# Expert weights loaded in pairs of chunks: one transfer of 1 MB in place of two of 512 KB

## The edit

GpSimd's twelve transfers a run become six. `raw_pair` covers two adjacent buffers, a transfer waits until both are free, and both chunks share one semaphore, on which ScalarE waits. The twelve chunks of the first run, which SyncE loads, are as before.

```diff
-        raw_loaded = [sem(f"raw_loaded{n}") for n in range(CHUNKS)]
+        raw_loaded = [sem(f"raw_loaded{n}") for n in range(CHUNKS // 2)]
...
-            def load_chunk(run_expert, c):
-                pool.dma_start(raw_chunk(c),
-                               l1_w[bass.ds(run_expert, 1), :, c * CH:(c + 1) * CH].rearrange("a p n -> p (a n)"))\
-                    .then_inc(raw_loaded[c], 16)
+            def raw_pair(c):
+
+                buf, at_chunk = (raw, c) if c < RING else (raw_late, c - RING)
+                return buf[:, at_chunk * CH:(at_chunk + 2) * CH]
+
+            def load_pair(run_expert, c):
+                pool.dma_start(raw_pair(c),
+                               l1_w[bass.ds(run_expert, 1), :, c * CH:(c + 2) * CH].rearrange("a p n -> p (a n)"))\
+                    .then_inc(raw_loaded[c // 2], 16)
...
-                for c in range(EARLY):
+                for c in range(0, RING, 2):
                     wait_converted(c, 0)
-                    load_chunk(expert, c)
+                    wait_converted(c + 1, 0)
+                    load_pair(expert, c)
                 load_bias(expert, BIAS)
                 pool.wait_ge(base_done, G * KD)
-                for c in range(EARLY, UG):
-                    wait_converted(c, 0)
-                    load_chunk(expert, c)
+                for c in range(RING, UG, 2):
+                    wait_converted(c + 1, 0)
+                    load_pair(expert, c)
...
-                        for c in range(UG):
+                        for c in range(0, UG, 2):
                             wait_converted(c, start)
-                            load_chunk(expert, c)
+                            wait_converted(c + 1, start)
+                            load_pair(expert, c)
                     expert = entry(pool, T_EXPERT, r, E - 1)
-                    for c in range(UG, CHUNKS):
-                        wait_converted(c, start_before)
-                        load_chunk(expert, c)
+                    for c in range(UG, CHUNKS, 2):
+                        wait_converted(c + 1, start_before)
+                        load_pair(expert, c)
...
-                    act.wait_ge(raw_loaded[c], run_before * 16 + 16)
+                    act.wait_ge(raw_loaded[c // 2], run_before * 16 + 16)
```

## The computation

```python
def _L0_cond_ref(x, w, W_base, b_base, As, Bs):
    out = jnp.einsum('btc,oc->bto', x, W_base) + b_base
    h = jnp.einsum('btc,erc->bter', x, As)
    lora = jnp.einsum('bter,eor,be->bto', h, Bs, w)
    return out + lora * SCALING

def _L1_cond_ref(x, opcode_onehot, W_up, b_up, W_gate, b_gate, W_down, b_down):
    expert = jnp.argmax(opcode_onehot, axis=-1)      # one expert of 8 for each sample
    up = jnp.einsum('bsd,bhd->bsh', x, W_up[expert]) + ...
    gate = jnp.einsum('bsd,bhd->bsh', x, W_gate[expert]) + ...
    hidden = jax.nn.silu(up) * gate
    return jnp.einsum('bsh,bdh->bsd', hidden, W_down[expert]) + ...

x = x + _L0_cond_ref(x, cond_8, ...)                 # x is 32 x 128 x 512, float32
x = x + _L1_cond_ref(x, cond_8, ...)                 # D = 512, H = 1024, E = 8
```

## Baseline

| | |
|---|---|
| median of 3 runs | 664.59 us (664.27 to 665.94) |
| the profiled execution: time / span | 664.68 us / 663.0 us |
| TensorE busy | 657.1 us (99%) |
| VectorE / ScalarE busy | 366.3 us (55%) / 299.7 us (45%) |
| GpSimd busy | 54.3 us (8%) |
| moved by DMA | 146.49 MB, mean 221 GB/s |
| granted TensorE clock | 1.0 of full speed |
| GpSimd's weight transfers | 84 of 512 KB: 42 to `raw` (median 5.7 us to landing), 42 to `raw_late` (8.8 us) |

### One profiled run, no edit

How to read it: one execution, slowest core, us unless ns; L and a number is a source line. 1 busy time by engine, 2 the same in 40 slices (tenths; PEclk the granted TensorE clock), 3 DMA queues, 4 the chain that set the end, 5 groups by cost and what they waited for, 6 DMA issues and landing times.

```text
span 663.0 us, 11227 instructions
## 1 busy us (share of the span) xinstructions
PE 657.1 (99%) x2888; PEld 541.3 (82%) x2888; DVE 366.3 (55%) x505; ACT 299.7 (45%) x434; POOL 54.3 (8%) x109
## 2 busy tenths in 40 slices
PE   8999999999999999999999999999999999999997
PEld 5888888888888888888888888888888888888886
DVE  4878887652257364736334636334748494635634
ACT  5222333322366354636334635335557574536533
POOL 0000000003002100200000300000303030100000
PEclk9999999999999999999999999999999999999999
DMA  8487988738968955786335885335889899743332
GB/s 284 126 253 247 306 268 267 214 122 256 335 219 273 304 179 177 259 287 190 111 111 174 277 278 172 111 111 191 288 274 369 293 355 327 250 154 117 105 119 86
DMA packets 79907, 146.49 MB, mean 221 GB/s; under 512 B 7185, under 2 KB 44818, under 8 KB 77970
## 3 DMA queue, kind: packets, MB, share of 16 engines
q1 hardware_dynamic: 60528, 82.73, 39.3%
q0 software_dynamic: 13888, 54.53, 24.6%
q10 hardware_dynamic: 5474, 9.06, 3.9%
HBM read 104.35 MB, written 41.94 MB: 221 GB/s over the span
## 4 chain that ended last, share of the span: by engine, by line
PE 98%; DMA 1%; SPq 0%; ACT 0%; DVE 0%; issue 0%
PE bank L990 33%; PE bank L992 33%; PE bank L991 33%; DMA l_raw<-l_w 1%; SPq L232 0%; DVE l_lo L765 0%; ACT l_hi L451 0%; SPq L229 0%; ACT row L557 0%
## 5 line engine op out<-in xcount | busy, mean ns | idle before, releaser
L514 ACT ACTIVATE bank<-bias 128x512 f32 (+1 forms) x128 | 76.6, 600 | 99.3 <-DVE hidden L859 74.9
L990 PE MATMUL bank<-w_hi,x_split_even 128*128 128x512 f32 x256 | 99.6, 389 | 0.0
L991 PE MATMUL bank<-w_lo,x_split_even 128*128 128x512 f32 x256 | 99.6, 389 | 0.0
L992 PE MATMUL bank<-w_hi,x_split_even 128*128 128x512 f32 x256 | 99.6, 389 | 0.0
L990 PE MATMUL bank<-w_hi,x_split_odd 128*128 128x512 f32 x256 | 99.6, 389 | 0.0
L991 PE MATMUL bank<-w_lo,x_split_odd 128*128 128x512 f32 x256 | 99.6, 389 | 0.0
L992 PE MATMUL bank<-w_hi,x_split_odd 128*128 128x512 f32 x256 | 99.6, 389 | 0.0
L990 PE MATMUL bank<-w_hi,hid_split 128*128 128x512 f32 x240 | 93.4, 389 | 0.0
L991 PE MATMUL bank<-w_lo,hid_split 128*128 128x512 f32 x240 | 93.4, 389 | 0.0
L992 PE MATMUL bank<-w_hi,hid_split 128*128 128x512 f32 x240 | 93.4, 389 | 0.0
L530 ACT ACTIVATE hid_split<-late 128x1024 fp32r<-128x1024 f32 x30 | 31.9, 1062 | 131.7 <-PE bank L992 77.3
(11 more groups left out here) (118 smaller groups left out, 879.2 us busy)
## 6 DMA issues: line engine op xcount, KB each, us to landing
raw<-l_w POOLq DMA_DIRECT2D x42, 512.0 KB, 5.7
raw_late<-l_w POOLq DMA_DIRECT2D x42, 512.0 KB, 8.8
late<-hid_scratch SPq DMA_DIRECT2D x124, 128.0 KB, 2.9
nat_scratch<-turned SPq DMA_DIRECT2D x32, 256.0 KB, 4.8
bias<-l_b POOLq DMA_DIRECT2D x8, 1024.0 KB, 6.9
hid_scratch<-late SPq DMA_DIRECT2D x16, 512.0 KB, 3.6
row<-nat_scratch SPq DMA_DIRECT2D x32, 256.0 KB, 3.1
out<-row SPq DMA_DIRECT2D x32, 256.0 KB, 2.1
```

The costliest lines, as they stand in the source:

```text
L514: nc.scalar.activation(q_ps[q][:, :], bias[:, bass.ds((run % 2) * BIAS + q * N, N)], ACT.Copy).then_inc(q_seeded, 1)
L990: nc.tensor.matmul(dst, still_hi, moving_hi, start=first and not onto, stop=False, skip_group_check=onto)
L991: nc.tensor.matmul(dst, still_hi, moving_lo, start=False, stop=False, skip_group_check=onto)
L992: return nc.tensor.matmul(dst, still_lo, moving_hi, start=False, stop=last, skip_group_check=onto)
```

## A guess before measuring

The prediction took TensorE to bound the kernel, with matmuls unchanged: 664.6 minus 0 for saved issuing, plus 0 to 0.3 us for delay, gave 664.8 us, range 663.8 to 667.0 us.

## Measured

Change in run time: +1.4%.

The changed kernel takes 674.91 us (median of 4 runs, 674.48 to 675.71) against 664.58 us before (median of 4 runs too): ratio 1.0143, 95% interval 1.0116 to 1.0171, or 10.3 us slower. The prediction was 664.8 us, and the time lies outside its range.

The account below looks back on a forecast made before the run.

Parts of the forecast that it names:

- TensorE bounds the kernel, so time can be won only by fewer matmuls: Where the change acts: TensorE's only waits are 1.5, 1.0 and 0.2 us, none on expert weights; saved GpSimd issuing gains nothing.
- The pair's first half is asked for about 1.1 us later, at no cost: At GpSimd's weight loads: a pair waits for both buffers, about 1.1 us, but they serve the next run, a step or more away.
- The tight place is a change between short runs: At 510 to 530 us: DMA engines full, residual row lands last, hidden state ready 527.69 us, taken 528.75 us; 1.06 us spare.
- The bytes to drain are unchanged, so the drain ends at nearly the same time: At the two tight run changes: even if the drain slips by 1.1 us, the stall is under 0.1 us each.
- Larger pieces of weights could push back the other queue's transfers by 3 us at each of two changes, 668.5 us: Strongest way to slower: residual row 3 us later, TensorE stands about 2 us per change; slower by over 0.3%: chance 0.13.

## Afterwards

### Why the prediction was wrong

**The cause of the outcome.** The kernel became 10.3 us slower (ratio 1.0143) because the weights of an expert reached each partition in pieces of 8 KB and no longer of 4 KB, one packet each. While GpSimd's queue was loading weights, SyncE's queue then got less done, and its small transfers, which carry the hidden states and residual rows, came late. With the same 1 MB transfers but pieces of 4 KB the kernel took 664.79 us, ratio 1.0006: neither the larger transfer nor the later issue costs anything. In the worst place, 154 to 172 us, SyncE's queue moved 0.93 MB and not 1.59 MB (with pieces of 4 KB in 1 MB transfers 1.57 MB); the load of the first sample's hidden state landed 5.1 us later, TensorE stood for 4.6 us and then ran at half its clock for 3.3 us.

The Trainium skill, "DMA: Bandwidth & Descriptors", section "Queues, rings and completion order", says that each engine goes round the queue rows that have work "at *packet* granularity". The traces agree in kind. From 157 to 165 us, where both queues have work, GpSimd's and SyncE's queues moved 528 and 554 packets before, and 349 and 326 in the changed kernel: nearly as many of one as of the other both times, with GpSimd's weight packets twice as large. A turn of exactly one packet, as the profile counts them, isn't shown: with 1 MB transfers and pieces of 4 KB the counts were 609 and 444.

**Step by step.**

- *TensorE bounds the kernel, so time can be won only by fewer matmuls.* Right: the 22 us of issuing that GpSimd saved were worth nothing.
- *The pair's first half is asked for about 1.1 us later, at no cost.* Right: 1 MB transfers with 4 KB pieces, and the same waits, cost 0.2 us, within the measurement.
- *The tight place is a change between short runs.* This step failed. The 1.06 us between the last step of VectorE and TensorE's use, read at 528 us, was real, though the hand-over takes 0.25 us of it, but it wasn't the smallest. Behind the first burst of weights the hidden state was ready at 169.13 us and taken at 169.71 us, 0.58 us to spare (with the same hand-over in it), with the DMA engines just as full (share 1.04 from 160 to 166 us). The prediction looked at the stretch with the highest DMA rate and not at every place where a burst of weights meets a load of hidden state. With pairs in the first burst alone, later weights chunk by chunk and every buffer at its old address, the kernel took 671.78 us against 664.87 us: 6.9 of the 10.3 us.
- *The bytes to drain are unchanged, so the drain ends at nearly the same time.* True of the sum of all transfers and false for the one that counts. In the first burst GpSimd's queue was given 5.5 MB and SyncE's 1.6 MB; the 0.5 MB of the hidden load lie in the middle of that drain, and they landed 5.1 us later. At the place that the prediction named the step held better: the residual row ended VectorE's wait 1.0 us later than before, measured against TensorE's lag, and TensorE lost 0.3 us where under 0.1 us was forecast, as the hand-over had not been counted.
- *Larger pieces of weights could push back the other queue's transfers by 3 us at each of two changes, 668.5 us.* This was the right mechanism, and slower by over 0.3% was given a chance of 0.13 only. For the late run changes even its size was near: TensorE lost 3.9 us there against the 3.9 us of that sum, but as 0.3, 0.8, 1.0 and 1.8 us in four places, so the match is partly luck. (The residual row's load, put at about 10 us, took 12.1 us before.) What the sum lacked is the place behind the first burst, with a load 5.1 us late and not 3 us, and the clock behind the stall there, 1.6 us.

**How the 10.3 us divide.** Pieces of 8 KB in the first burst alone cost 6.9 us (4.5 us of waiting, about 1.9 us of lower clock and restart, 0.5 us late in the kernel). Pieces of 8 KB everywhere but in the first burst cost 1.7 us (666.9 against 665.18 us on one chip). The remaining 1.7 us appear only with both together, at the last run changes. Counted by when the same matmul starts, the changed kernel loses 6.5 us behind the first burst and 3.9 us from 535 us on. That late loss is 0.5 us with 8 KB pieces in the first burst alone, and 1.9 us with them in the later ones alone. But it isn't fixed by the pieces: with the first burst held back until the first hidden state had landed, and all of GpSimd's weights in pieces of 8 KB, the kernel took 665.29 us and the late loss is 0.4 us. So without an early stall it moves between 0.4 and 1.9 us with the timing, and that the early stall itself makes it larger is likely, not shown.

One load goes along with the late loss. The residual row that VectorE takes at 540 us before, and at 549 us in the changed kernel, took 7.5 us to land before, 8.6 us with the first burst held back, 8.9 us with 8 KB pieces in the first burst alone, 9.0 us with them in the later ones alone, and 10.0 us in the changed kernel; VectorE waited 0, 0, 0.5, 0.6 and 1.4 us for it. What lengthens it isn't settled. The order of issues was the same in the changed kernel and with the first burst held back, but a store of hidden state issued at the change before took 9.4 us to land in the one and 8.1 us in the other (8.4 us in the kernel before).

**What didn't decide anything.** With transfers of 512 KB in 8 KB pieces, each to 64 of the 128 partitions, the kernel took 727.98 us; the direction fits, but these transfers were slow in themselves. Pieces of 2 KB in memory changed neither the packet count nor the time (664.6 us), so whether packets below 4 KB would help the small transfers was not tried.

### What to carry to other kernels

A transfer has two sizes: its bytes and its contiguous piece in each partition. Where queues shared full DMA engines here, the piece set what the other queue got and the size of the transfer didn't, so a merging of transfers should keep the pieces as they are, or be timed first against the small transfers that feed the bounding engine. List every place where a burst of large transfers overlaps a small one that an engine is about to need, and take its spare time from the trace; here the 0.58 us at 169 us counted, and the average of a busy stretch showed nothing of it. A stall of some microseconds on TensorE is to be priced with the clock behind it, here 1.6 us on top of 4.6; behind waits of 0.5 to 1.5 us it stayed at full speed.

### What the runs showed of the hardware

- Packets: a contiguous piece of 8 KB went as one packet (84 transfers became 42, and GpSimd's packets fell by 6,048 = 42 x 144, which is 128 data packets and 16 others for each transfer), two separate pieces of 4 KB as two, and two of 2 KB as one.
- Transfers to 64 partitions: with the engines equally full, 238 GB/s where transfers to 128 partitions moved 367 GB/s. The Trainium skill, "SBUF — State Buffer", section "Door 1: The DMA port swizzle", says that bandwidth depends on how many of the 16 ports the partitions reach, and that the upper half of the partitions switches to the other port of each cluster. The rate measured here agrees in direction.
- Addresses: moving the buffers placed behind a small tile by 128 bytes, and nothing else, made the second layer's fp32r matmuls come every 232 ns and not every 226 ns at an unchanged clock, and the kernel 14.3 us slower (679.18 us, one run). The same shift of 128 bytes under pairs in the first burst cost about as much (685.84 us against 671.78 us with the buffers in place). First-layer matmuls kept their pace in both. Which of the moved buffers matters was not tried.
- After TensorE had stood for 4.6 us, its granted clock was 0.50 of full speed (1.2 GHz) for the next 3.3 us. After waits of 0.5, 0.7 and 1.5 us, from 552 to 572 us, it was 1.00 (2.4 GHz).
